# Gated delta attention and a quantized dense layer: the remembered values in two parts, the read-out one chunk later, projections in the closing chunks

## The diff under test

The matmuls of the remembered values for tokens 0 to 7 of a window stay ahead of its first solve; those for tokens 8 to 63 move into its first chunk, half of the heads ahead of the transpose and half behind it. The read-out of a window moves behind the first take-off of the next one. The last matmuls of the output projection and of the dense layer move into the two closing chunks (slots 7 and 15), and the gate's start one slot later. The squares and their sum are taken in two halves, the first in slots 9 and 10; the residual is added in two halves, in slots 14 and 15.

```diff
--- TensorE
             for hp in (0, 2, 4, 6, 1, 3, 5, 7):
                 if w > 0 and hp < 2:
                     e.wait_ge(*at("snew", (w, hp)))
+                mm = remembered_by(w, hp, 0, 8)
+            mm.then_inc(*tick("k8", w))
+
+        def remembered_by(w, hp, t0, t1):
+            b = w % 2
+            for h2 in range(2):
+                r0 = h2 * 64
+                mm = e.matmul(P_R[b][r0:r0 + 64, hp * 64 + t0:hp * 64 + t1],
+                              s_s[r0:r0 + 64, b * 512 + hp * 64:b * 512 + (hp + 1) * 64],
+                              s_lkt[r0:r0 + 64, b * 512 + hp * 64 + t0:b * 512 + hp * 64 + t1],
+                              start=False, stop=True, skip_group_check=True)
+            return mm
+
+        def read_out(w, r):
+            b, r0 = w % 2, r * 64
+            e.wait_ge(*(at("yh", w) if r else at("qs", w)))
+            for n in range(4):
                 for h2 in range(2):
-                    r0 = h2 * 64
-                    mm = e.matmul(P_R[b][r0:r0 + 64, hp * 64:(hp + 1) * 64],
-                                  s_s[r0:r0 + 64, b * 512 + hp * 64:b * 512 + (hp + 1) * 64],
-                                  s_lkt[r0:r0 + 64, b * 512 + hp * 64:b * 512 + (hp + 1) * 64],
+                    o, y = n * 128 + h2 * 64, (2 * n + r) * 64
+                    mm = e.matmul(P_Y[b][h2 * 64:(h2 + 1) * 64, y:y + 64],
+                                  s_lqk[r0:r0 + 64, b * 512 + o:b * 512 + o + 64],
+                                  s_utk[r0:r0 + 64, o:o + 64],
                                   start=False, stop=True, skip_group_check=True)
-            mm.then_inc(*tick("ks", w))
+            mm.then_inc(*tick("yq" if r else "yh", w))
...
-        IDLE = {4: 2, 5: 2, 6: 2, 8: 2, 9: 1, 10: 2, 11: 3, 12: 3, 13: 1, 14: 2}
+        IDLE = {4: 2, 5: 2, 6: 2, 9: 1, 10: 3, 11: 3, 12: 3, 13: 1, 14: 2}

         def spread(w, c, q, slot):
+            if c == 0:
+                e.wait_ge(*at("rd", (w, 0)))
+                for hp in (0, 2, 4, 6):
+                    remembered_by(w, hp, 8, 64)
             turn_u(w, c)
+            if c == 0:
+                for hp in (1, 3, 5, 7):
+                    mm = remembered_by(w, hp, 8, 64)
+                mm.then_inc(*tick("ks", w))
             post(q, slot, 0)
...
             e.wait_ge(*at("ute", (w, c)))
+            if c == 0:
+                e.wait_ge(*at("ks", w))
             take_off(w, c, c + 1, c + 2).then_inc(*tick("rc", (w, c + 1)))
+            if c == 0 and w > 0:
+                read_out(w - 1, 0)
+                read_out(w - 1, 1)
...
         def close(w):
-            b = w % 2
+            b, q, slot = w % 2, w // 2, w % 2 * 8 + 7
+            post(q, slot, 0)
             e.wait_ge(*at("uh", (w, 6)))
...
+            post(q, slot, 1)
             e.wait_ge(*at("lk2%d" % b, w))
...
+            post(q, slot, 2)
             if w + 1 < NW:
                 remembered(w + 1)
-            e.wait_ge(*at("qs", w))
-            for r in range(2):
...
+            if w + 1 == NW:
+                read_out(w, 0)
+                read_out(w, 1)
...
-        GATE = (((0, 0), (0, 0), (0, 2)), ((2, 3), (3, 6), (6, 8)), ((8, 9), (9, 11), (11, 12)),
-                ((12, 13), (13, 15), (15, 16)))
+        GATE = (((0, 0), (0, 0), (0, 0)), ((0, 1), (1, 4), (4, 6)), ((6, 7), (7, 9), (9, 11)),
+                ((11, 12), (12, 14), (14, 16)))
...
-                if slot == 10 and part > 0:
-                    queried(2 * q + 1, *((0, 0), (4, 6), (6, 8))[part])
+                if slot == 10:
+                    queried(2 * q + 1, *((4, 5), (5, 6), (6, 8))[part])
...
-                if (slot, part) in ((5, 1), (8, 0)):
+                if (slot, part) in ((5, 1), (7, 0)):
...
-                if slot == 8:
-                    dense(p, s_wo, "wof", 0, 1, *((0, 1), (1, 2), (2, 3))[part])
+                if slot == 7:
+                    dense(p, s_wo, "wof", 0, 1, *((0, 3), (3, 4), (4, 6))[part])
                 if slot == 9:
-                    dense(p, s_wo, "wof", 0, 1, *((3, 4), (4, 5), (5, 6))[part])
-                if slot == 10 and part == 0:
-                    dense(p, s_wo, "wof", 0, 1, 6, 9)
+                    dense(p, s_wo, "wof", 0, 1, *((6, 7), (7, 8), (8, 9))[part])
...
-            if q >= 3 and slot == 0:
-                dense(q - 3, s_wf, "ff", 32, 1, *LATE[part])
+                if slot == 15:
+                    dense(p, s_wf, "ff", 32, 1, *((4, 7), (7, 8), (8, 9))[part])
--- ScalarE
+        def squares(p, oh):
+            e.wait_ge(*at("yq", 2 * p + oh))
+            e.activation(out=s_ya[:, oh * 512:(oh + 1) * 512], in_=P_Y[oh][:], func=AF.Square
+                         ).then_inc(*tick("ysq", (p, oh)))
         def post(q, slot):
+            if slot == 9 and 1 <= q < NPAIR:
+                if q >= 2:
+                    e.wait_ge(*at("xd", q - 2))
+                squares(q, 0)
...
                 if slot == 0:
-                    e.wait_ge(*at("yq", 2 * p + 1))
...
+                        squares(0, 0)
+                    squares(p, 1)
--- VectorE
-                e.wait_ge(*at("ks", w))
+                e.wait_ge(*at("k8", w))
...
+                    if p == 0:
+                        e.wait_ge(*at("ysq", (p, 0)))
+                        own(e.tensor_reduce(out=s_sm[:, 0:8], in_=hd(s_ya[:, 0:512]), axis=AX.X, op=ALU.add))
                     e.wait_ge(*at("ysq", (p, 1)))
-                    d = own(e.tensor_reduce(out=s_sm[:, 0:16], in_=hd(s_ya[:]), axis=AX.X, op=ALU.add))
+                    d = own(e.tensor_reduce(out=s_sm[:, 8:16], in_=hd(s_ya[:, 512:1024]), axis=AX.X, op=ALU.add))
...
+                if slot == 10 and q < NPAIR:
+                    e.wait_ge(*at("ysq", (q, 0)))
+                    e.tensor_reduce(out=s_sm[:, 0:8], in_=hd(s_ya[:, 0:512]), axis=AX.X, op=ALU.add)
...
                 if slot == 14:
...
-                    e.tensor_tensor(xr, xr, s_yb[:], ALU.add).then_inc(*tick("x1", p))
+                    e.tensor_tensor(xr[:, 0:512], xr[:, 0:512], s_yb[:, 0:512], ALU.add
+                                    ).then_inc(*tick("x1", (p, 0)))
+                if slot == 15:
+                    e.tensor_tensor(xr[:, 512:1024], xr[:, 512:1024], s_yb[:, 512:1024], ALU.add
+                                    ).then_inc(*tick("x1", p))
```

More of the change, by code:

```diff
@@ L1356, in mid @@
                 e.copy(s_ct[:], as_bf(P_SU)).then_inc(*tick("xde", q - 2))
+        def squares(p, oh):
+            e.wait_ge(*at("yq", 2 * p + oh))
+            e.activation(out=s_ya[:, oh * 512:(oh + 1) * 512], in_=P_Y[oh][:], func=AF.Square
+                         ).then_inc(*tick("ysq", (p, oh)))
         def post(q, slot):
+            if slot == 9 and 1 <= q < NPAIR:
+                if q >= 2:
+                    e.wait_ge(*at("xd", q - 2))
+                squares(q, 0)
             if 1 <= q <= NPAIR:
                 p = q - 1
-                xr = s_xr[:, (p % 2) * D:(p % 2 + 1) * D]
                 if slot == 0:
-                    e.wait_ge(*at("yq", 2 * p + 1))
                     if p == 0:
                         e.wait_ge(*at("dc", NPAIR - 1))
[L1367 to L1371, removed]
+                        squares(0, 0)
+                    squares(p, 1)
             if q >= 3 and slot == 1:
```

## The program it belongs to

```python
q, k, v, gate = (x @ Wq.T), (x @ Wk.T), (x @ Wv.T), (x @ Wg.T)     # x: layer-normed, 16 heads of 64
beta = sigmoid(x @ Wb.T); alpha = exp(-exp(A_log) * softplus(x @ Wa.T + dt_bias))
q = q / norm(q) / 8; k = k / norm(k)
def step(S, (k_t, q_t, v_t, beta_t, a_t)):      # one token
    S = S * a_t
    kv_mem = k_t @ S                            # the remembered value
    delta = (v_t - kv_mem) * beta_t
    S = S + outer(k_t, delta)
    return S, q_t @ S                           # the read-out
ctx = rmsnorm(ys) * silu(gate)
x = x + layernorm(ctx @ Wo.T + bo)
x = x + layernorm(quantize_fp6(layernorm(x)) @ quantize_fp6(Wf).T + bf)
```

## The kernel as it stood

| | before |
|---|---|
| median of 3 runs | 1475.95 us |
| profiled execution, its own time | 1473.25 us |
| its span (core 6, the slowest) | 1471.7 us |
| spans of the cores | 1445.1 to 1471.7 us |
| PE, POOL, DVE, ACT busy | 75%, 65%, 64%, 56% |
| mean granted clock, core 6 | 0.882 |
| chain: PE, DVE, ACT, issue | 46%, 23%, 12%, 9% |

### Its profile

One profiled execution on the slowest core, in us unless ns is written; L12 is line 12 of the kernel. 1 busy time (PEld: TensorE's weight loads), 2 busy tenths in 40 slices (PEclk: granted clock), 3 DMA queues, 4 the chain that ended last, 5 costly groups with the idle time before them and its releaser, 6 DMA issues.

```text
span 1471.7 us, 33012 instructions; the slowest of 8 cores (1445.1 to 1471.7 us)
## 1 busy us (share of the span) xinstructions
PE 1096.8 (75%) x9857; PEld 583.4 (40%) x9984; DVE 944.3 (64%) x2434; ACT 820.0 (56%) x2235; POOL 960.2 (65%) x882
## 2 busy tenths in 40 slices
PE   0489888888984378787877887878787778878752
PEld 0244444444442144344344443444444444444420
DVE  1347888885652245667776767677677776776752
ACT  0165656666563245466566566565566665675631
POOL 7113636463415647778987988988888889789323
PEclk9899999999997557789998889898979988898975
DMA  9985655555457886675876767668558758666100
GB/s 156 180 204 149 208 163 191 173 165 166 163 153 195 218 171 139 150 164 122 181 158 145 169 153 168 146 151 183 144 135 193 161 128 185 153 139 138 37 29 29
DMA packets 196230, 226.52 MB, mean 154 GB/s; under 512 B 88115, under 2 KB 108883, under 8 KB 196058
## 3 DMA queue, kind: packets, MB, share of 16 engines
q1 hardware_dynamic: 188106, 211.78, 58.6%
q0 software_dynamic: 7952, 12.62, 5.7%
HBM read 168.46 MB, written 63.96 MB: 158 GB/s over the span
## 4 chain that ended last, share of the span: by engine, by line
PE 46%; DVE 23%; ACT 12%; issue 9%; DMA 4%; SPq 2%; POOL 1%; another core or an unknown queue 1%; DVEq 0%; ACTq 0%; POOLq 0%
PE bank L789 12%; PE bank L968 6%; PE bank L1065 5%; PE bank L931 3%; DVE p_ L1692 3%; DMA w_v<-Wv 3%; PE bank L1081 3%; DVE p_ L1682 3%; PE bank L958 2%; PE bank L1044 2%; DVE bank L1688 2%; DVE p_ L1686 2%; PE bank L779 2%; PE bank L996 2%; ACT sgm L1327 2%
## 5 line engine op out<-in xcount | busy, mean ns | idle before, releaser
L968 PE MATMUL bank<-bd,utc 64*64 64x64 f32 (+3 forms) x1280 | 141.2, 297 | 86.8 <-ACT utc L1295 60.6
L1682 DVE TENSOR_TENSOR p_<-tx,bank 128x128 f32<-128x128 f32 x256 | 72.3, 283 | 204.9 <-PE bank L968 153.2
L1319 ACT ACTIVATE bd<-ad,hm 128x96 f32<-128x96 f32 (+1 forms) x512 | 180.4, 419 | 0.0
L1295 ACT COPY utc<-bank 64x128 f32<-64x128 f32 x224 | 58.0, 259 | 184.2 <-PE bank L958 183.8
L717 POOL TENSOR_TENSOR pd<-are,tx 128x512 f32<-128x512 f32 (+2 forms) x96 | 154.3, 1608 | 0.0
L968 PEld LDWEIGHTS bank<-bd,utc 128*64 128x64 f32 (+1 forms) x1280 | 76.2, 146 | 186.2 <-issue 182.8
L620 POOL TENSOR_TENSOR kd_<-khq,gneg_ 128x1024 f32<-128x1024 bf16 x16 | 30.4, 1901 | 165.2 <-PE bank L815 127.7
L1305 ACT COPY u_<-bank 128x32 f32<-128x32 f32 x224 | 40.9, 183 | 139.7 <-DVE p_ L1692 137.2
L958 PE MATMUL bank<-idf,u_ 128*64 128x128 f32 x224 | 68.9, 307 | 61.6 <-DVE u_ L1695 42.7
L723 POOL TENSOR_TENSOR tx<-tx,pd 128x256 f32<-128x256 f32 x96 | 93.8, 977 | 13.8
L996 PE MATMUL bank<-wo_,idb 128*128 128x512 bf16 x303 | 100.4, 410 | 3.0 <-issue 3.0
(11 more groups left out here) (198 smaller groups left out, 3025.0 us busy)
## 6 DMA issues: line engine op xcount, KB each, us to landing
are<-sdc SPq DMA_DIRECT2D x64, 1024.0 KB, 13.3
x_<-x SPq DMA_DIRECT2D x16, 512.0 KB, 5.9
sk<-k_ SPq DMA_DIRECT2D x32, 256.0 KB, 5.1
skt<-kt_ SPq DMA_DIRECT2D x16, 512.0 KB, 3.2
sqt<-qt_ SPq DMA_DIRECT2D x16, 512.0 KB, 3.5
sqk<-qm_ SPq DMA_DIRECT2D x32, 256.0 KB, 4.0
lkt<-skt SPq DMA_DIRECT2D x32, 256.0 KB, 15.6
ad<-sa SPq DMA_DIRECT2D x256, 32.0 KB
```

The costliest lines, as they stand in the source:

```text
L968: mm = e.matmul(r[h2 * 64:(h2 + 1) * 64, :, lo * 8:hi * 8], s_utc[0:k1, u0 + h2 * 64:u0 + (h2 + 1) * 64], bd[:, h2, :, (lo - 1) * 8:(hi - ...
L1319: block = e.activation(out=bd[:, :, hp], in_=ad, func=AF.Copy, scale=s_hm[:, hp:hp + 1])
L1682: first = e.tensor_tensor(p1, sq4(t3, 0), row4(r3[:, :, 0:4]), ALU.mult)
```

## Forecast, written ahead of the run

No engine fills the loop; the ring of DVE solve, PE transpose and PE take-off sets the end. Per pair 2.25 + 0.6 - 0.9, about 2 us; 16 pairs give 32 us: 1444 us, range 1423 to 1465.

## Measured

The edit cost 4.6% of the run time.

The kernel after took 1542.52 us (median of 4 runs, 1539.62 to 1542.86), the kernel before on the same chips 1473.74 us. The ratio is 1.0463, with an interval of 1.043 to 1.0497: slower, where faster was forecast.

A forecast was written before the change was run, and what follows sets the result against it.

The forecast's parts named there:

- the mean of one pair at low and one at full clock: Window loop: savings of 2.8 us at lower and 1.7 us at full clock per pair, averaged to 2.25 us.
- The saving by fewer columns: Ahead of the first solve: remembered matmuls at 8 columns save some 0.6 us a pair at lower clock, 0.2 at full.
- charged 0.9 us a pair: Cost of 32 added matmul instructions per window before the first take-off and three projection matmuls in each closing chunk's waits.
- strongest way to the other side: Weight loads set the 8-column pace, nothing saved before the solve; 1 us a pair net loss, 1492 us; slower 0.07.
- The residual in halves: Ahead of a pair's last solve: halving the addition takes out about 1.2 us at lower clock, 0.9 us at full.
- The sum of squares in halves: The 1.22 us reduction, halved, takes another 0.6 us out of a pair's ring at full clock.
- The chunks freed of matmuls: First chunk loses seven matmuls but gains read-out, about 0.6 us; other window's closing chunk and slot 10 give 0.6 us.
- the late read-out: Read-out leaves the stretch ahead of the first transpose, saving 0.4 us in a pair at lower clock.

## Afterwards

### Why the prediction was wrong

**The main cause is the clock, which the prediction took as given.** It used costs at either level, took the mean of one pair at low and one at full clock, and so left the share of time at each as it was. In the kernel after, TensorE's granted clock fell to the half level behind every closing chunk (the last of the 8 chunks of a window): 424 us of the loop over the windows at the low level against 216 us. Adding three 512-column matmuls per window, in a wait of TensorE of 0.75 us behind the 8-column ones, took the low time back to 207 us and the time from 1542.52 to 1487.01 us, although it is more work. The two differ in nothing but these matmuls: 217 us less at the low level went with 53 us less in the loop (975.1 to 922.1 us), 0.24 us for each. By that rate the 208 us more of low clock are about 51 of the 70 us lost, an estimate, and rather low, since the added matmuls are not free. Where the effect is cleanest, in the first five chunks of the second window of every pair, the changed kernel lost 51.0 us with 177 us more at the low level, and the added matmuls brought back all of it.

The rest stays open. The kernel with the added matmuls had as little low time as the kernel before and was still 0.87% slower, 13.9 us (1487.01 against 1473.12). Its loss lies in the first three chunks of every pair, which took 24.8 us more than before; they still had 34 us more at the low level there, besides the second set of weight loads and the added matmuls, and the three were not separated.

**The saving by fewer columns: wrong.** The prediction counted on half of the remembered matmuls' time going when only 8 of their 64 columns stay ahead of the first solve. Measured at full clock, 32 instructions took 1.10 us with 8 columns and 1.15 us with 64, a saving of 0.05 us. The other 56 columns put another 32 instructions into the first chunk, twice 0.68 us at full clock, and 1.07 us for a half at the low one. The prediction charged 0.9 us a pair for these and for the projection matmuls moved into the closing chunks. With the division alone in the kernel before, the first chunks of the two windows lost 51.0 us over 16 pairs, 3.2 us a pair with what the clock took; the closing chunks, which got the projections, grew by only 0.2 us in sum over the whole run, though one of them also got the second half of the residual. The prediction's strongest way to the other side, that weight loads set the pace and nothing is saved, was right in this; it put the net loss at 1 us a pair and 1492 us in all, and had not the clock.

"TensorE: Matmul & The Clock Gate" in the Trainium skill, section "LDWEIGHTS (loading the stationary operand)", states that loading time goes with the columns of the weights; that agrees with the nearly equal times, since both forms load 64. Its formula gives 53 ns for a load of 64, an estimate by that page. Here the records of these loads last 135 ns in the median, and one instruction of 64 columns followed the other every 30 ns (0.93 us from the first start to the last of 32), so the measurement decides.

**The residual in halves: right in place, wrong in size.** The prediction took 0.9 to 1.2 us a pair out of the chain by adding the residual in two halves, in the last two chunks of a pair (slots 14 and 15). The first half did shorten slot 14, by 0.67 us (3.53 to 2.86 us at full clock), but the second stood in the chain ahead of the next pair's first solve, 1.06 us, and slot 15 grew from 5.29 to 5.87 us. In sum slots 14 and 15 won 9.0 us over the run, or 0.56 us a pair. That this is due to the halving is not shown: with only the remembered values divided, and the residual whole, the same slots won 15.0 us, the addition taking 1315 ns instead of 2028. The sum of squares in halves, another 0.6 us in the prediction, took 0.68 and 0.69 us instead of 1.21 us; what that gave in the chain was not separated.

The prediction also read the addition's 2.57 us as its price at the low clock and 1.85 us as that at full clock. TensorE's clock was full in both: it fell at 946.7 us, behind the addition. What differed is what GpSimd did beside it, a wide multiplication with the 2.57 us and two narrow additions with the 1.85 us (kernel before):

```profile
940.92 2.03 POOL L717 TENSOR_TENSOR pd<-are,tx 128x1024 f32<-128x1024 f32 x1
941.46 2.57 DVE L1791 TENSOR_TENSOR xr<-xr,yb 128x1024 f32<-128x1024 f32 x1
...
887.17 2.79 POOL L723 TENSOR_TENSOR tx<-tx,pd 128x256 f32<-128x256 f32 x2
887.32 1.85 DVE L1791 TENSOR_TENSOR xr<-xr,yb 128x1024 f32<-128x1024 f32 x1
```

**The chunks freed of matmuls: wrong.** The prediction had 0.6 us a pair from the first chunk of a pair, freed of seven matmuls, and 0.6 us more from the first closing chunk and slot 10, the third chunk of the second window, freed of three projection matmuls. The first chunk grew by 3.7 us over the run, the first closing chunk stayed as it was (5.63 and 5.62 us), and slot 10 grew by 18.5 us, as it ran at a mean clock of 0.55 where it had 0.94. With the projections moved and nothing else but the halves, the kernel took 1490.46 us, 1.2% more than before, at a clock of 0.86: the chunks they left were those where the clock then fell. Time on TensorE was not all that these matmuls gave.

**What each part did.** Undivided remembered values took 1542.52 to 1505.77 us, the read-out put back 1542.52 to 1501.01 us (so the late read-out, from which the prediction had 0.4 us a pair, lost by it instead), emptied closing chunks raised it to 1565.93 us, and the division alone in the kernel before cost 2.9% (1517.04 us). No part carries the loss alone: each single part that was tried, the division or the moved projections with the halves, lowers the clock to about 0.86; all together give 0.83. That full closing chunks themselves lower the clock is not supported, since it stayed at 0.84 with them emptied. The moved projections were not tried without the halved residual and squares, so the two are not told apart.

### What to carry to other kernels

In a kernel whose TensorE stands between its two clock levels, a matmul moved away from a thin stretch may cost more by the clock than its duration frees; look at the granted clock of the stretches that lose work before adding up what they gain. Fewer streamed columns do not shorten a matmul whose time does not depend on them: measure two widths before splitting one. Half of a task moved behind a wait is only free if the wait outlasts it. Before taking two durations of one VectorE instruction for two clock levels, look at what GpSimd does beside each.

### What the runs showed of the hardware

The clock fell although TensorE was busy: 5.77 of 7.00 us ahead of the fall, almost as in the kernel before (5.59 of 7.00 us), where it did not fall. What differed is what the busy time held: narrow matmuls of 8 and 56 columns and a wait of 0.75 us, instead of 64-column ones with the read-out behind them; three 512-column matmuls in the wait kept it up. They both fill the wait and are wide; which of the two did it was not separated. "TensorE: Matmul & The Clock Gate" in the Trainium skill, section "The HAM clock gate (the "warmup" mystery)", states that the lower clock is the default state and activity lifts it. The kernel with added work, faster and with half the low time, agrees. Only two levels, 0.50 and 1.00, occur in the traces of this case.

The same VectorE addition of 128x1024 took 1315 ns on average in one kernel and 2028 ns in another that differs in the remembered matmuls alone. Its time goes with what GpSimd runs beside it. In the kernel before, over eight cores, the 27 of 128 additions with no GpSimd instruction beside them took 1.22 us, and the 71 that met GpSimd's multiplication of line 717 took 1.94 to 2.62 us. With the division alone none of the 128 met that multiplication, and they took 1.21 to 1.97 us. So the shorter chunks 14 and 15 there go with another place of GpSimd's work. By what way one engine slows the other no run here shows.
